# A decoder layer on one core: two tiles as a unit, with q and k projected in split numbers

**Profile.** How to read it: one execution, slowest core, us unless ns; L and a number is a source line. 1 busy time by engine, 2 the same in 40 slices (tenths; PEclk the granted TensorE clock), 3 DMA queues, 4 the chain that set the end, 5 groups by cost and what they waited for, 6 DMA issues and landing times.

```text
span 986.0 us, 45696 instructions
## 1 busy us (share of the span) xinstructions
PE 936.9 (95%) x18882; PEld 846.4 (86%) x18882; DVE 879.4 (89%) x1476; ACT 715.2 (73%) x1542; POOL 805.6 (82%) x967
## 2 busy tenths in 40 slices
PE   1799999999999999999999999999999999999975
PEld 1788888899899899989989998999999899989863
DVE  1789999989999999999999999999999999999862
ACT  2167777778778777877787787778778777877773
POOL 1567888888898889888888988898898889888764
PEclk9899999999999999999999999999999999999996
DMA  3444334334333433443343334334343433433300
GB/s 121 102 100 101 88 82 99 88 80 101 89 92 86 106 81 86 100 95 89 82 106 82 90 94 100 86 80 106 85 93 88 106 80 84 102 93 88 86 16 15
DMA packets 64403, 87.45 MB, mean 89 GB/s; under 512 B 13536, under 2 KB 47456, under 8 KB 64352
## 3 DMA queue, kind: packets, MB, share of 16 engines
q1 hardware_dynamic: 64352, 86.73, 37.2%
HBM read 15.37 MB, written 4.19 MB: 20 GB/s over the span
## 4 chain that ended last, share of the span: by engine, by line
PE 90%; DMA 2%; SPq 2%; POOL 2%; issue 2%; ACT 1%; DVE 1%; POOLq 0%; ACTq 0%; DVEq 0%
PE slot L342 23%; PE bank L383 11%; PE slot L407 11%; PE slot L391 6%; PE slot L376 6%; PE slot L367 6%; PE slot L400 5%; PE slot L348 3%; PE slot L349 3%; PE slot L350 3%; PE bank L476 3%; PE slot L357 2%; PE bank L416 2%; PE bank L434 2%; PE bank L465 1%
## 5 line engine op out<-in xcount | busy, mean ns | idle before, releaser
L342 PE MATMUL slot<-xnT,w_qk 128*128 128x128 f32 x2048 | 243.7, 278 | 3.6 <-ACT v L584 3.1
L342 PEld LDWEIGHTS slot<-xnT,w_qk 128*128 128x128 f32 x2048 | 238.1, 195 | 4.8 <-ACT v L584 3.9
L823 POOL TENSOR_TENSOR cprobs<-cexps,cinv 128x1024 f32<-128x1024 f32 x64 | 121.8, 1903 | 68.5 <-DVE cinv L660 65.1
L781 POOL TENSOR_TENSOR qT<-q_cos,q_swap 128x1024 f32<-128x1024 f32 x64 | 152.0, 2376 | 9.5 <-DMA q_swap<-q_sin 7.3
L798 POOL TENSOR_TENSOR kT<-k_cos,k_swap 128x1024 f32<-128x1024 f32 x64 | 151.7, 2371 | 0.7 <-DMA k_swap<-k_sin 0.7
L787 POOL TENSOR_TENSOR probs<-exps,pinv 128x1024 f32<-128x1024 f32 x64 | 122.1, 1907 | 12.7 <-DVE pinv L690 12.7
L383 PE MATMUL bank<-wo,oT 128*128 128x128 f32 x1024 | 124.8, 275 | 0.0
L383 PEld LDWEIGHTS bank<-wo,oT 128*128 128x128 f32 x1024 | 119.4, 192 | 0.0
L771 POOL TENSOR_TENSOR rstd<-veps,neg_half 128x1 f32<-128x1 f32 x192 | 105.6, 550 | 15.0
L594 ACT ACTIVATE ck_j<-bank,cbk_j,jmask 128x128 f32<-128x128 f32 x256 | 97.0, 467 | 0.0
L570 ACT COPY oT<-slot 128x1024 f32<-128x1024 f32 x64 | 64.9, 1014 | 34.2 <-PE slot L376 34.2
(11 more groups left out here) (92 smaller groups left out, 2287.3 us busy)
## 6 DMA issues: line engine op xcount, KB each, us to landing
q_swap<-q_sin SPq DMA_DIRECT2D x256, 128.0 KB, 2.4
k_swap<-k_sin SPq DMA_DIRECT2D x256, 128.0 KB, 2.3
x_in<-in_x SPq DMA_DIRECT2D x64, 64.0 KB, 1.7
x_res<-in_x SPq DMA_DIRECT2D x64, 64.0 KB, 1.9
ctxT<-in_ctx_t SPq DMA_DIRECT2D x64, 64.0 KB, 1.8
out_y<-y SPq DMA_DIRECT2D x64, 64.0 KB, 1.8
w_qk<-in_w_k SPq DMA_DIRECT2D x1, 512.0 KB, 3.9
w_qk<-in_w_q SPq DMA_DIRECT2D x1, 512.0 KB, 3.8
```

The costliest lines, as they stand in the source:

```text
L342: last = mm(cols, w[:, pair * P:(pair + 1) * P], xT[:], start=True, stop=True)
L781: tt(qT[:], q_cos[:], q_swap[:], ALU.add).then_inc(g_q, 1)
L823: tt(cprobs[:], cexps[:], for_heads(cinv, SEQ), ALU.mult).then_inc(g_cprobs, 1)
```

**Old kernel.**

| what | value |
|---|---|
| time, median of 3 runs (lowest, highest) | 987.17 us (986.58, 988.91) |
| the profiled execution: time, span | 987.84 us, 986.0 us |
| TensorE matmuls busy | 936.9 us, 95% |
| VectorE busy | 879.4 us, 89% |
| GpSimd busy | 805.6 us, 82% |
| ScalarE busy | 715.2 us, 73% |
| chain that ended last, TensorE's share | 90% |
| of it, the q and k projections (L342) | 23% |

**Computes.**

```python
def layernorm(x): return (x - mean(x)) / sqrt(var(x) + 1e-5)

# self-attention, 16 heads of 64, causal, rotary embedding on q and k
q, k, v = split(layernorm(x) @ W_qkv)          # each 128 -> 1024
q, k = rotary(q), rotary(k)
p = softmax(where(causal, q @ k.T / 8, -1e9))
x = x + (p @ v) @ W_out
# cross-attention to ctx, 16 heads of 8
h = layernorm(x)
p = softmax((h @ Wq.T + bq) @ (ctx @ Wk.T + bk).T * 8 ** -0.5)
x = x + (p @ (ctx @ Wv.T + bv)) @ Wo.T + bo
# feed-forward with signs of the weights
w = (weights >= 0) * 2.0 - 1.0
x = x + clip(layernorm(x) @ w.T * scale + bias, -100, 100)
```

**Modification.** Two tiles a and b make a unit, and a step of each engine handles tiles of several units (8 unit stages). `xnT_hi` and `xnT_lo` hold both tiles side by side, and q and k are projected for both at once with 256 moving columns in the three-term form of v; each PSUM slot then holds half of the heads of two tiles. The matrix `centre` (identity minus 1/128) is multiplied into w_q, w_k, w_v, cwq and fw in the setup, so the three shift instructions of ScalarE and the three negations of VectorE per tile are left out. Nearly all working buffers are doubled, softmax is written in place (`exps`, `cexps`, `q_cos`, `k_cos`), and each engine's order is a new one, in which the stages overlap otherwise. The counts of wide VectorE, ScalarE and GpSimd operations per tile and the DMA bytes per tile are as before. The diff, cut to its core:

```diff
-    LAST_STAGE = 10
-    LAST_STEP = NT - 2 + LAST_STAGE
+    LAST_STAGE = 7
+    LAST_STEP = NT // 2 - 2 + LAST_STAGE
...
-            def projection_t(psum, w, xT):
-                for pair, cols in enumerate(squares(psum)):
-                    last = mm(cols, w[:, pair * P:(pair + 1) * P], xT[:], start=True, stop=True)
+            def projection_t(psum, of, half, t):
+                hi_x, lo_x = xnT_hi[t.upar], xnT_lo[t.upar]
+                for i in range(PAIRS // 2):
+                    pair, cols = (PAIRS // 2) * half + i, psum[:, i * 2 * P:(i + 1) * 2 * P]
+                    hi, lo = (w[of][:, pair * P:(pair + 1) * P] for w in (w_hi, w_lo))
+                    mm(cols, hi, hi_x[:], start=True, stop=False)
+                    mm(cols, hi, lo_x[:], start=False, stop=False)
+                    last = mm(cols, lo, hi_x[:], start=False, stop=True)
                 return last
...
+                        pe.wait_ge(centre_ready, 1)
+                        for i, of in enumerate(SPLIT_ORDER):
+                            if i == 2:
+                                pe.wait_ge(fw_ready, 1)
+                                mm(REST[:, 0:D], centre[:], cwq_raw[:], start=True, stop=True)
+                                mm(REST[:, D:2 * D], centre[:], fw_raw[:], start=True, stop=True).then_inc(rest_centred, 1)
+                                pe.wait_ge(rest_split, 1)
+                            pe.wait_ge(w_in[of], 16)
+                            for to, cols in zip(halves(SPLIT_SLOT[of]), halves(w_raw[of])):
+                                last = mm(to, centre[:], cols, start=True, stop=True)
+                            last.then_inc(w_centred, 1)
...
-                    reduce(nmean[0][:], mv[0][:, 0:1], AX_X, ALU.add, negate=True).then_inc(d_nm[0], 1)
...
-                    nc.scalar.activation(shift[0][:], nmean[0][:], ACT.Identity, scale=rstd[0][:]).then_inc(a_nb[0], 1)
...
-                    nc.scalar.activation(xn[:], x_in[t1.par][:], ACT.Identity, bias=shift[0][:], scale=rstd[0][:]).then_inc(a_xn[0], 1)
+                    nc.scalar.activation(xn[0][a0.par][:], x_in[a0.par][:], ACT.Identity, scale=rstd[0][a0.par][:]).then_inc(a_xn[0], 1)
...
-                    tt(qT[:], q_cos[:], q_swap[:], ALU.add).then_inc(g_q, 1)
+                    tt(q_cos[0][b1.upar][:], q_cos[0][b1.upar][:], q_swap[0][:], ALU.add).then_inc(g_q0, 2)
```

More of the change, by code:

```diff
@@ L49, in decoder_layer @@
         bank = [ctx.enter_context(nc.psum_tensor(f"bank{i}", [P, BANK], F32)) for i in range(2)]
[L52 to L55, removed]
         wo = sb("wo", [P, PAIRS, D])
+        cwq_raw = sb("cwq_raw", [P, D])
         cwq = sb("cwq", [P, D])
@@ L92, in decoder_layer @@
[L92 to L104, removed]
@@ L133, in decoder_layer, with two @@
[L133 to L140, removed]
+        w_hi = [sb(f"w_hi{i}", [P, F], F32R) for i in range(3)]
+        w_lo = [sb(f"w_lo{i}", [P, F], F32R) for i in range(3)]
+        def two(name, shape, dt=F32):
+            return [sb(f"{name}{i}", shape, dt) for i in range(2)]
@@ new lines, in decoder_layer @@
+        x_in = two("x_in", [P, D])
+        x_res = two("x_res", [P, D])
+        stats = [two(f"stats{i}_", [P, 6]) for i in range(3)]
+        mv = [two(f"mv{i}_", [P, 2]) for i in range(3)]
+        veps = [two(f"veps{i}_", [P, 1]) for i in range(3)]
+        rstd = [two(f"rstd{i}_", [P, 1]) for i in range(3)]
+        xn = [two(f"xn{i}_", [P, D]) for i in range(3)]
+        xnT = two("xnT", [P, P])
+        xnT_hi = two("xnT_hi", [P, 2 * P], F32R)
+        xnT_lo = two("xnT_lo", [P, 2 * P], F32R)
@@ new lines, in decoder_layer @@
+        q_sin, q_swap, k_sin, k_swap = (two(n, [P, F]) for n in ("q_sin", "q_swap", "k_sin", "k_swap"))
+        q_cos = [two(f"q_cos{i}_", [P, F]) for i in range(2)]
+        k_cos = [two(f"k_cos{i}_", [P, F]) for i in range(2)]
+        v = two("v", [P, F])
+        exps = two("exps", [P, H, SEQ])
+        probs = two("probs", [P, H, SEQ])
+        pmax = two("pmax", [P, H])
+        psum_ = two("psum_", [P, H])
+        pinv = two("pinv", [P, H])
+        pT = two("pT", [P, PAIRS, P])
+        oT = two("oT", [P, PAIRS, P])
@@ new lines, in decoder_layer @@
+        x1 = two("x1", [P, D])
+        x1_bo = two("x1_bo", [P, D])
+        x1nT = two("x1nT", [P, P])
+        ctxT = two("ctxT", [P, P])
+        cqT = two("cqT", [P, P])
+        ck_j = two("ck_j", [P, GROUP, P])
+        cv_m = two("cv_m", [P, H * BLOCK])
+        cexps = two("cexps", [P, H, SEQ])
+        cprobs = two("cprobs", [P, H, SEQ])
+        cmax = two("cmax", [P, H])
+        csum = two("csum", [P, H])
+        cinv = two("cinv", [P, H])
+        cpT = two("cpT", [P, PAIRS, P])
@@ L143, in decoder_layer @@
+        coT = two("coT", [P, P])
+        x2 = two("x2", [P, D])
+        x2nT = two("x2nT", [P, P])
+        f_raw = two("f_raw", [P, D])
+        f_biased = two("f_biased", [P, D])
+        f_clipped = two("f_clipped", [P, D])
+        y = two("y", [P, D])
+        w_raw = [a[:].rearrange("p h k -> p (h k)") for a in (probs[0], probs[1], cprobs[0])]
         w_in = [sem(f"w_in{i}") for i in range(3)]
-        ident_loaded, rope_loaded, mask_loaded, rest_in = map(
-            sem, ["ident_loaded", "rope_loaded", "mask_loaded", "rest_in"])
+        ident_loaded, rope_loaded, mask_loaded, small_in, rest_in = map(
+            sem, ["ident_loaded", "rope_loaded", "mask_loaded", "small_in", "rest_in"])
@@ L204, in __init__, with tile, run @@
                 self.base, self.off = base, off
[L206 to L212, removed]
+            def tile(self, stage, half):
+                return Tile(self.base, self.off + 2 * (1 - stage) + half)
+        def run(eng, body, first=-1):
+            for s in range(first, LOOP_FROM):
+                body(Step(2 * s))
+            with eng.Fori(2 * LOOP_FROM, 2 * LOOP_TO - 1, 4) as s:
@@ L213, in run @@
                 body(Step(s, 0))
-                body(Step(s, 1))
+                body(Step(s, 2))
             for s in range(LOOP_TO, LAST_STEP + 1):
[L216 to L233, removed]
+                body(Step(2 * s))
@@ L239, in read_out @@
-                tile = Tile(s.base, s.off + 1 - stage - (len(held) - 1 - me + back) // len(held))
+                stage, half, done = held[(me - back) % len(held)]
+                tile = Tile(s.base, s.off + 2 * (1 - stage - (len(held) - 1 - me + back) // len(held)) + half)
                 if tile.exists():
                     return done, tile.n + 1
[L242 to L247, removed]
+            return FIRST_IN[[held is of for of in (in_slot0, in_slot1, in_slot2, in_bank0, in_bank1)].index(True)]
@@ L272, in _ @@
             sp.dma_start(ident[:], ident_in).then_inc(ident_loaded, 16)
-            sp.dma_start(w_qk[1][:], w_k).then_inc(w_in[1], 16)
+            sp.dma_start(w_raw[0], w_q).then_inc(w_in[0], 16)
             for table in range(2):
@@ L276, in _ @@
                     sp.dma_start(rope_raw[:, table, twice, :], rope_in[table][0:SEQ, :]).then_inc(rope_loaded, 16)
-            sp.dma_start(w_qk[0][:], w_q).then_inc(w_in[0], 16)
-            sp.dma_start(w_v[:], w_v_in).then_inc(w_in[2], 16)
+            sp.dma_start(x_in[1][:], x[P:2 * P, :]).then_inc(x_loaded[1], 16)
+            for dst, src in small_loads:
+                sp.dma_start(dst, src).then_inc(small_in, 16)
+            sp.dma_start(w_raw[1], w_k).then_inc(w_in[1], 16)
+            sp.dma_start(w_raw[2], w_v_in).then_inc(w_in[2], 16)
             sp.dma_start(mask[:], mask_in).then_inc(mask_loaded, 16)
+            for dst, src in rest_loads:
+                sp.dma_start(dst, src).then_inc(rest_in, 16)
             def swap(to, of, done):
@@ L319, in step @@
-                if tx.exists():
-                    if tx.exists(2):
-                        sp.wait_ge(a_xn[0], tx.n - 1)
-                    sp.dma_start(x_in[tx.par][:], x[bass.ds(tx.n * P, P), :]).then_inc(x_loaded[tx.par], 16)
-            step(Step(-1))
-            for i in range(3):
-                sp.wait_ge(w_in[i], 16)
-            for dst, src in rest_loads:
-                sp.dma_start(dst, src).then_inc(rest_in, 16)
-            step(Step(0))
+                a0, b0, b2, a3, b4, a6 = (s.tile(*at) for at in ((0, 0), (0, 1), (2, 1), (3, 0), (4, 1), (6, 0),))
@@ new lines, in step @@
+                b7, = (s.tile(*at) for at in ((7, 1),))
+                if b2.exists():
+                    sp.wait_ge(d_q0sin, b2.n + 1)
+                    sp.sem_inc(s_to_q0)
+                    swap(q_swap[0], q_sin[0], q0_swapped)
+                if b7.exists():
+                    if not b7.looped:
+                        sp.wait_ge(g_y, b7.n + 1)
+                    sp.sem_inc(s_to_y)
+                    sp.dma_start(out[bass.ds(b7.n * P, P), :], y[b7.par][:]).then_inc(y_stored[b7.par], 16)
@@ new lines, in step @@
+                if b4.exists():
+                    sp.sem_inc(s_to_res)
```

(256 more changed lines are left out.)

965 lines of the change are left out of this document (499 added, 466 removed).

**After the run.** New time over old: 1.0503, so slower.

The changed kernel takes 1038.16 us (median of 4 runs, 1031.84 to 1040.6) against 986.88 us before: ratio 1.0503, 95% interval 1.0457 to 1.0548. The span of the profiled execution is 1038.7 us.

What follows compares the result with a forecast made beforehand. TensorE was taken to bound the kernel, with VectorE about as full after the change. 13.55 us a tile for 64 tiles, 867 us, plus 70 us for filling and draining gave 937 us, range 916 to 962 us.

Steps and rivals of the forecast that it cites:

- 13.55 us a tile: Steady part of the changed kernel: 13.55 us a tile, 867 us for 64 tiles, a gain of 45 us.
- filling and draining: Both ends of the pipeline together: 70 us, within 15 us either way, against about 74 us before.
- two full engines in fixed orders will wait for each other a little: Steady part: TensorE at 13.4 and VectorE at 13.2 to 13.3 us a tile, with waits giving 13.55 us.
- TensorE's work: TensorE's matmuls per tile: from about 14.25 us to 13.4 us, through cheaper q and k projections.
- a saving of 0.8 us a tile: q and k projections on TensorE: 24 matmuls a tile at 0.115 us, 2.75 us in place of 3.57.
- VectorE as a second limit: VectorE's work per tile: 13.6 us, less three negations of 0.14 us at most, leaves 13.2 to 13.3 us.
- The rival that was named: q and k projections: 256-column matmuls take 0.23 us, 5.5 us a tile, kernel near 1,110 us; slower overall had 0.04.

**Why the prediction was wrong.**

**What was foreseen.** 937 us, from 13.55 us a tile times 64 and 70 us for filling and draining. 1038 us was measured. The step that failed is "two full engines in fixed orders will wait for each other a little. I take 13.55 us a tile": it took for granted that TensorE is never short of instructions. Between 400 and 700 us a tile took 16.1 us, and none of TensorE's waits was for another engine.

**The main cause.** The change doubles TensorE's loop body from two to four tiles, because its buffers alternate by unit of two tiles. That body is not kept between passes. At each of the ten jumps back TensorE is idle for 2.9 to 3.8 us, while a packet of instructions is being moved, stops once more soon after, and then runs for a part of the next 12 us at 1.2 in place of 2.4 GHz. A pass took 63.9 us where its work at the full clock is 54.4. With TensorE's loop written out and every matmul, wait and order kept, the changed kernel took 974.9 us in place of 1038.2. And with nothing but TensorE's loop body doubled to four tiles, the kernel before went from 989.3 to 1055.7 us. The loss appears and goes with the loop's form alone. That TensorE waits for its code there is read from the packets and from these two runs; the profile itself puts the pieces down to nothing.

**The second part.** Even without jumps, code that is not kept costs time. The kernel before became 27 us slower (989.3 to 1016.5) when its loop, whose two-tile body stayed in place, was written out. The changed kernel pays something of that kind too: 14.29 us a tile when written out, against 13.6 in a stretch cleared of stalls, 0.7 us a tile or 45 us over 64. All pauses that its trace lists there are put down to issue; that they are this stream of code is likely, but was not tested by itself. So the 101 us between forecast and result are 63 us for jumps and the clock behind them, as measured, and 38 us of the rest: about 45 for the pauses and the longer matmul groups around them, less 10 because filling and draining took 974.9 - 64 x 14.29 = 60 us and not 70.

**TensorE's work: nearly right, by two misses that cancel.** 13.4 us a tile of work and 0.15 of waits between the engines were forecast; the stretch cleared of stalls gave 13.6 of work, and no such wait was listed between 200 and 900 us. In the projections of q and k a saving of 0.8 us a tile was forecast (3.57 to 2.75, with 0.115 us a matmul). The trace has 0.12 us a matmul, 2.88 us a tile: a saving of 0.69, or 44 us over 64 tiles.

**VectorE as a second limit: its work was right, but it didn't limit the changed kernel.** 13.2 to 13.3 us a tile were forecast. With TensorE's loop written out VectorE was busy 277.41 of 300 us, 277.41 / (6,027 / 287) = 13.2 us a tile. TensorE waited for it nowhere between 200 and 900 us. With bfloat16 operands besides, where a tile took 300 / (4,948 / 215) = 13.04 us (215 recorded matmuls a tile there), VectorE was busy 299.10 of 300 us: that is where it comes into play.

**What the change is worth on equal terms.** Both loops written out, 1016.5 to 974.9 us: 42 us faster, where 50 were forecast. That the two are so close is in part luck: the steady part gained (14.78 - 14.29) x 64 = 31 us where 45 were forecast, and the two ends took 60 us in place of 71, where a gain of 4 was forecast. With four-tile bodies for both, 1055.7 to 1038.2 us: 18 us faster. What the change gave up was the two-tile body, which it can't use as it stands and which was worth 27 us to the kernel before against its written-out form and 66 against a four-tile body.

**The rival that was named** (a 256-column split matmul as slow as one with 512 columns, 1,110 us) did not happen: 0.12 us against 0.23. The kernel became slower on a way that the forecast didn't name.

**How the code is loaded.** The queue of instructions moved 165 packets in the changed kernel and 38 before, the idle piece lies at the jump, and a packet begins in each of the ten pieces. The Trainium skill ("Runtime: NRT & Kernel Launch", section "Instruction fetch mechanics") says that instructions come in blocks of 16 KiB, and that a taken branch to code outside what is held stalls the engine until the block is there. The trace agrees: 165 packets with 2.70 MB are 16 KiB each. That section of the Trainium skill gives TensorE room for 2,048 instructions. The changed kernel with bfloat16 operands, 1,720 recorded loads and matmuls in the body, still stalled ten times, up to 3.6 us, so as a bound on a loop body that figure is too high here; the measurement decides. The same section of the Trainium skill calls the cost of passing from block to block mostly hidden; written out, the kernel before lost 27 us.

**What to carry to other kernels.**

When a change lengthens a loop body, count the instructions of the busiest engine in it (a float32 matmul was recorded as two loads and two matmuls) and compare with a body that is known to run without pieces of "issue" at its first instruction. Where the body must be longer than that, write the loop out for that engine, or make it longer still so that it jumps less often: here ten, four and no jumps gave 1038, 1003 and 975 us. Read packets of the instruction queue, the waits put down to issue and the granted clock together, since here the engine at its limit, idle with no other engine to wait for, was waiting for its code.

**What was unexpected of the hardware.**

- A loop body of 1,180 recorded loads and matmuls on TensorE ran with no idle piece at its jumps (300.00 of 300 us busy), while bodies of 1,720, 2,296 and 2,360 stood still for 2.7 to 3.8 us at every one.
- Written-out code wasn't free on an engine at its limit: 27 us in 989, and 14.78 in place of 14.29 us a tile.
- A pause cost more than its idle time: around two short pauses of 1.47 us together, the groups of matmuls that they interrupt took 0.87 us more than the same groups uninterrupted.
- The clock's answer to a pause differed. Behind all ten pauses of 2.9 to 3.8 us in the changed kernel it fell (0.62 to 0.90 over the next 12 us, 0.94 over 300 us). In the kernel before with the long body it fell behind four of eleven pauses of 2.7 to 3.0 us (0.86) and not behind the other seven (1.00), and the longest pause was among the seven. A jump cost 6.3 us in the one and 3.6 in the other.
- A loop with jumps loaded more than the same loop written out: 165 packets against 146, 132 against 110 with bfloat16 operands, and 168 against 149 in the kernel before.
